# First expert layer: the rows of x are multiplied by their weight on ScalarE at the head of a step, VectorE only works out the weight

### Which function is being tuned?

```python
def body(acc, ew):
    e, wu, wd = ew
    w_t = jnp.sum(jnp.where(sel == e, top_scores, 0.0), axis=-1)
    xe = xf * w_t[:, None]
    h = jnp.square(jax.nn.relu(xe @ wu.T))
    return (acc + h @ wd.T, None)
```

### Which lines change?

VectorE no longer multiplies the rows of x. It writes the sum of the two masked scores into a small buffer `wxs`, and ScalarE multiplies x in place, one instruction for each tile of 128 rows. ScalarE does this for block j+2 as the first thing in step j, ahead of the high part of the up weights; for block 0 ahead of everything else. One of VectorE's waits on its own earlier instruction falls away, and it gets a wait that keeps it from overwriting a weight that is still in use.

```diff
+            wxs = [mb(f"wxs{i}", [P, BT // P]) for i in range(2)]
...
+                def weigh_x(j, par):
+                    act.wait_ge(M["w_ready"], j + 1)
+                    for t in range(tiles_of(i, j)):
+                        last = act.activation(xsc[par][:, t, 0:D], xsc[par][:, t, 0:D], ACT.Copy, scale=wxs[par][:, t:t + 1])
+                    last.then_inc(M["x_set"], 1)
...
                 def step(j, n, par, taken=True, more=True):
 
                     m = n if par else n + 1
+                    if i == 0 and more:
+                        weigh_x(j + 2, par)
                     for ch in range(CH):
...
                 act.nop().then_inc(M["h_raw"], CH)
+                if i == 0:
+                    weigh_x(0, 0)
                 high_up(0, 0, 0, 0)
...
                         chn.link(dve.tensor_tensor(wr[:, :, 0:K0], mi[:, :, 0:K0], rows[:, :, R_W:R_W + K0], ALU.mult))
-                        chn.link(dve.tensor_tensor(wr[:, :, 0], wr[:, :, 0], wr[:, :, 1], ALU.add))
-                        dve.tensor_tensor(rows[:, :, 0:D], rows[:, :, 0:D],
-                                          wr[:, :, 0:1].broadcast_to((P, T, D)), ALU.mult).then_inc(M["x_set"], 1)
+                        if not isinstance(j, int) or j >= 2:
+                            dve.wait_ge(M["x_set"], j + (-1))
+                        dve.tensor_tensor(wxs[par][:, 0:T], wr[:, :, 0], wr[:, :, 1], ALU.add).then_inc(M["w_ready"], 1)
```

More of the change, by code:

```diff
@@ L298, in build @@
                     ("up_in0", "up_in1", "down_in0", "down_in1", "bias_even", "bias_odd", "dbias_even", "dbias_odd", "y_added") if i else
-                    ("up_even", "up_odd", "down_even", "down_odd", "relu_ready"))})
+                    ("up_even", "up_odd", "down_even", "down_odd", "relu_ready", "w_ready"))})
         def turn0(stage, b):
@@ L1726, in experts @@
                 with dve.Fori(1, (L["PB"] - 2) // 2) as t:
-                    chn.enter(t + (-1), 2 * (CH + (3 if i == 0 else 2)))
+                    chn.enter(t + (-1), 2 * (CH + 2))
                     step(2 * t, t, 0)
```

### What did one profiled run look like?

The page is one execution under the profiler, slowest core; times in us unless marked ns, Lnnn a source line. Parts: engine busy times, 40 slices in busy tenths (PEclk is TensorE's granted clock), DMA queues, the critical chain, the costliest instruction groups (busy, mean ns, idle before and its releaser), DMA issues.

```text
span 1132.2 us, 21013 instructions
## 1 busy us (share of the span) xinstructions
PE 885.8 (78%) x6394; PEld 731.5 (65%) x6394; DVE 774.4 (68%) x1900; ACT 565.5 (50%) x1098; POOL 305.1 (27%) x289
## 2 busy tenths in 40 slices
PE   3767239999742789888898740999999999998884
PEld 2345239999710344545455430999999999998884
DVE  2476659998743665566564234889889898877883
ACT  1344038887600145534445301676676676666672
POOL 1015413333220122122425324033233233232111
PEclk9887569999966789989979665899999999998997
DMA  7001277777467263643702017778878878878883
GB/s 244 19 5 68 85 230 233 232 231 234 138 226 126 61 133 74 117 72 115 151 7 73 20 57 263 218 208 233 241 211 230 244 209 224 234 206 224 250 236 65
DMA packets 132641, 182.50 MB, mean 161 GB/s; under 512 B 17217, under 2 KB 96642, under 8 KB 132578
## 3 DMA queue, kind: packets, MB, share of 16 engines
q1 hardware_dynamic: 114866, 153.27, 47.3%
q0 software_dynamic: 14208, 23.67, 9.9%
q10 hardware_dynamic: 3504, 4.80, 1.2%
HBM read 140.98 MB, written 40.35 MB: 160 GB/s over the span
## 4 chain that ended last, share of the span: by engine, by line
PE 36%; DMA 23%; DVE 17%; issue 12%; ACT 4%; POOL 4%; SPq 3%; DVEq 0%; POOLq 0%; ACTq 0%
DMA out<-ysb,desti 10%; PE bank L942 8%; PE bank L956 8%; DMA token_y<-ysb,desti 4%; DMA qst<-qk_rows 3%; PE oacc L770 3%; PE spare L837 2%; PE sT L759 2%; PE spare L787 2%; SPq L533 2%; DVE wup L1639 2%; PE spair L737 2%; DMA qk_rows<-slo 1%; POOL sorted_x L1259 1%; DVE nm L1760 1%
## 5 line engine op out<-in xcount | busy, mean ns | idle before, releaser
L942 PE MATMUL bank<-xT,wup 128*128 128x256 f32 (+1 forms) x2232 | 278.3, 285 | 16.1 <-DVE xT L1651 16.1
L942 PEld LDWEIGHTS bank<-xT,wup 128*128 128x128 f32 x2232 | 272.4, 196 | 19.8 <-DVE xT L1651 15.8
L956 PE MATMUL bank<-wdn,hid 128*128 128x256 f32 x1884 | 244.3, 289 | 2.7 <-DVE wdn L1645 2.7
L956 PEld LDWEIGHTS bank<-wdn,hid 128*128 128x128 f32 x1884 | 233.9, 195 | 3.0 <-DVE wdn L1645 3.0
L1287 POOL DMA_INDIRECT out<-ysb,desti x59 | 111.1, 1883 | 315.9 <-ACT ysb L1116 283.5
L1760 DVE TENSOR_REDUCE nm<-spair 128x2 f32<-128x1024 f32 (+3 forms) x128 | 101.7, 820 | 66.6 <-PE spair L744 65.9
L1100 ACT ACTIVATE hraw<-bank,bup 128x256 f32<-128x256 f32 (+1 forms) x280 | 107.8, 441 | 78.5 <-PE bank L942 78.5
L1070 ACT ACTIVATE wup<-wraw_up 128x1024 fp32r<-128x1024 f32 (+1 forms) x116 | 98.3, 883 | 62.1 <-DMA wraw_up<-in_up 62.1
L1659 DVE TENSOR_TENSOR hid<-hraw,hid 128x512 fp32r<-128x512 f32 (+1 forms) x186 | 113.3, 609 | 6.4
L1162 ACT ACTIVATE pT<-sT 128x384 f32<-128x384 f32 (+1 forms) x192 | 92.3, 526 | 49.4 <-PE sT L759 47.6
L1645 DVE TENSOR_TENSOR wdn<-wraw_down,wdn 128x1024 fp32r<-128x1024 f32 (+1 forms) x116 | 114.6, 1004 | 1.1 <-ACT wdn L1080 1.1
(11 more groups left out here) (211 smaller groups left out, 1073.1 us busy)
## 6 DMA issues: line engine op xcount, KB each, us to landing
wraw_up<-in_up SPq DMA_DIRECT2D x93, 512.0 KB, 4.5
wraw_down<-in_L_ffn_Wdown SPq DMA_DIRECT2D x70, 512.0 KB, 4.9
wraw_down<-in_dn SPq DMA_DIRECT2D x23, 512.0 KB, 4.7
xsc<-sorted_x SPq DMA_DIRECT2D x40, 264.0 KB, 2.8
kst<-qk_rows SPq DMA_DIRECT2D x48, 128.0 KB, 4.4
qst<-qk_rows SPq DMA_DIRECT2D x48, 128.0 KB, 7.1
bdn<-in_L_ffn_bdown SPq DMA_DIRECT2D x35, 128.0 KB, 3.7
pT<-token_y SPq DMA_DIRECT2D x4, 1024.0 KB, 11.7
```

The source lines that it names most:

```text
L942: last = pe.matmul(bank[1 + ch][:, m * W:(m + 1) * W], wup[par][:, w, c * L["H"] + h * P:c * L["H"] + (h + 1) * P], xT[par][:, v, c * W:(c ...
L956: last = pe.matmul(bank[5 + par][:, t * D:(t + 1) * D], hid[par][:, v, (h * n + t) * P:(h * n + t + 1) * P], wdn[par][:, w, h * D:(h + 1) ...
```

### How fast was the old version?

| | before |
|---|---|
| median of 3 runs | 1138.08 us (1137.96 to 1143.17) |
| the profiled execution's own time | 1134.01 us |
| its span | 1132.2 us |
| TensorE busy | 885.8 us (78%) |
| VectorE busy | 774.4 us (68%) |
| ScalarE busy | 565.5 us (50%) |
| GpSimd busy | 305.1 us (27%) |
| granted clock, mean | 0.878 |

### What was predicted before the run?

VectorE paced the step before; after, a closed ScalarE-VectorE loop would: 1.75 us more in each of 14 full steps (24.5 us), 1.3 in each of 7 small ones (9), half a microsecond at the start, 34 in all: 1172 us, range 1161 to 1184.

### What happened to the run time?

Change in run time: +4.7%.

The changed kernel takes 1188.78 us (median of 3 runs, 1186.21 to 1192.01) against 1138.08 us before (1137.96 to 1143.17). The ratio is 1.047, 95% interval [1.0417, 1.0522]: slower, by about 51 us where 34 had been forecast. The profiled execution of the changed kernel was the slowest of its three, 1192.01 us with a span of 1190.2 us, so the two traces differ by 58 us.

The account below looks back on a forecast made before the run.

Parts of the forecast that it names:

- ScalarE loses its lead and a loop is closed: First expert layer: ScalarE, now running ahead, can't begin a step before VectorE's weight, which follows ScalarE's last square; 1.75 us more per full step.
- The loop is a whole ScalarE step, then VectorE's split and the weight, 8.5 us: Steps of 256 rows: ScalarE 5.5 us plus 0.8, split to weight 1.8, handovers and low part 0.4; 8.5 against 6.76.
- ScalarE's share, 6.3 us: ScalarE's part of the 256-row loop: 5.5 us of present work plus 0.8 us for the product.
- A step of 128 rows, 5.13 us and then 6.4: Small steps of the first expert layer: 5.13 us before, estimated 6.4 after; 1.3 more in each of 7, 9 us.
- The added product costs ScalarE 0.8 us: Per 256-row step: two ScalarE instructions like the 0.42 us one on 128x256, about 0.8 us; VectorE loses its 0.69 us product.
- If ScalarE kept its lead, 1130 us: Rival: VectorE's shorter head lets TensorE close its idle 0.35 us a step, 1130 us; faster by over 0.5% had chance 0.04.
- The start adds half a microsecond, the rest of the kernel nothing: Layer start adds half a microsecond; the layer ends before the second attention can start, so all 34 us reach the end.
- More if TensorE were granted a lower clock: Upside risk to the time: TensorE, busy for 6.4 of 8.5 us, granted a clock below 1.00; no size given.

### Why was the prediction wrong?

The forecast was 1172 us (1161 to 1184); 1188.78 us was measured. The direction and half of the mechanism held, the size did not.

The main cause of the measured outcome: at the head of the step ScalarE must wait for a weight that VectorE writes only after the stores of an earlier block have landed, and the result that feeds those stores is taken behind that wait. The loop runs through memory, takes 10.2 us a step against 6.8 before, and costs about 51 us in all. A shorter loop, between ScalarE and VectorE alone, is left when it is opened: taking the result out of PSUM ahead of the wait gave back 33 of them (1155.92 us); having VectorE work out the weight before it waits for the stores gave back 25 (1164.10 us). Putting the product late in the step, with the same instructions, gave back all that can be measured (1141.03 us, ratio 1.0003 [0.997, 1.0036]).

- ScalarE loses its lead and a loop is closed: right. With the wait left in and the product left out altogether the kernel still took 1174.08 us.
- The loop is a whole ScalarE step, then VectorE's split and the weight, 8.5 us: this loop exists, and its size was nearly right. With the weight freed from the stores a step took 8.26 us, with the result taken first 7.90 us. But it was not the longest one. This is the step that failed: between VectorE's split and the weight the sum put 1.8 us, read from a step of before in which the stores had landed already, and it had no term for the stores. ScalarE's share, 6.3 us, was right (245.77 to 252.01, the start of the product to the end of the last square). But after the change the same stretch held 3.9 us (252.24 to 256.17, the start of the split to the end of the weight), 1.9 of it VectorE idle until the stores landed.
- Why it is easily missed: the row of the stores shows GpSimd busy for 0.96 us, which looks harmless; the 4 to 5 us to landing stand only in the chain of waits. That chain, in the profile of before, gave 4% of the span to these stores, 45 us by 0.04 x 1132, all in this layer. In every second step the store's landing reached VectorE just as it came to the destinations (landed at 234.66, destinations at 234.86), with nothing to spare. The change moved the result that feeds the store 3.3 us later against the weight. The Trainium skill, in "Perfetto Trace Analysis", section "DMA Instruction — SWDGE (GPSIMD)", warns of this: the shown end of such an instruction is the end of descriptor generation, not of the data's movement. The trace agrees: 0.96 us shown, 4.2 us in the median from issue to landing.
- A step of 128 rows, 5.13 us and then 6.4: both off. The 5.13 us was one late step; the mean of six was 5.87 us, since some waited up to 1.7 us for stores already. After, it was 8.25 us; with the weight freed from the stores 6.69 us, with the result taken first 6.17 us.
- The added product costs ScalarE 0.8 us: right, 0.81 us from its start to the next instruction's. But what it costs depends on the place: at the head it is in the loop; late in the step it took 0.35 us out of the 1.1 us that ScalarE had waited for the transpose, and the step grew by 0.33 us.
- If ScalarE kept its lead, 1130 us: with the product late in the step it kept it, but the kernel took 1141.03 us, and TensorE, idle for 0.35 us a step before, was idle for 0.9 us a step (8.6 of 70 us).
- The start adds half a microsecond, the rest of the kernel nothing: the rest was right (820.3 and 819.7 us behind the layer). From its first to its fourth weight the layer took 1.3 us longer (20.42 and 21.75 us), and it started 1.7 us earlier.
- More if TensorE were granted a lower clock: it was, 0.83 instead of 1.00 from 184 to 254 us, and TensorE's down product took 4.2 us instead of 3.1. It stood outside the loop: TensorE waited 2.3 to 2.6 us a step for x all the same, and the chain of waits of that stretch holds no piece of it. A lower clock isn't needed for the loss either: with the wait alone it was 1.00 in the same stretch, and 36 us were lost. That the clock cost nothing in the changed kernel is read from the chain; no run isolates it.

### What carries over to other kernels?

An engine that runs ahead is not only using up slack: its lead starts other things early, here the stores. Before putting a wait at the head of its step, list all that stands behind that place in its stream, and follow each item, through transfers too, to see whether it leads back to what is waited for. If it does, the step can become as long as that whole loop, and, as here, no engine looks full. Work that moves to another engine belongs where its input is ready already; there the same 0.9 us a step was nearly free.

### What did the runs show of the hardware?

The time from issue to landing of the same indirect store (128 rows of 1 KB, 128 KB) was not the same from kernel to kernel, and did not follow the load of the DMA engines. From 184 to 254 us, for the first and second store of a step together the median was 3.2 us in the kernel before, at a DMA share of 0.75, but 4.2 us in the changed one at a share of only 0.51, and 2.9 us with the result taken first at 0.61. With the weight worked out before the stores it was 4.0 us at 0.59, nearly the same share. In the changed kernel the second store was issued at 250.40, 0.3 us after a load of 512 KB (250.11); in the kernel before that load came 1.9 us behind it (230.76 and 232.62). That the loads in the same moment slow the store would fit, but wasn't tried alone. The Trainium skill, "DMA: Bandwidth & Descriptors", section "Anatomy of one DMA — SWDGE (gpsimd) path", puts the cost of such a transfer at about 2.0 us plus the bytes at 436 GB/s and most of the 2 us on the receipt of the write; an estimate from it is 2.3 us for 128 KB. The fastest here took 2.4 us, but in the loop it was up to 4.7 us, and there the measurement decides.

The granted clock did not follow TensorE's busy share here. In the same 70 us (184 to 254) it was 0.83 in the changed kernel with TensorE busy for 53.9 us and 1.00 with the wait left in and the product left out and TensorE busy for 51.1 us. In the first the timeline has one gap a step, ahead of the transpose, of 2.3 to 2.6 us; in the second it has two, of 0.4 to 1.4 us ahead of the transpose and of 1.4 to 1.5 us ahead of the up product.
